# Second cross-attention: first columns and queries in halves, fillers moved, the exponential's table taken earlier

## The diff under test

Block C's first unit is started in halves of 256 columns. `transposes_x("C", 0)` and `project("q", "C", 0, 3)` are replaced by `columns_and_queries_c()`: after the same 66 fillers, tiles 0 and 1 are turned into one work bank and tiles 2 and 3 into the next (entries `xTh` 0 and 1 of the list, in place of `xT` and `q`). ScalarE copies each half. TensorE then waits for the experts' last SiLU, and for each half for its copy, and makes the queries of 256 columns in score banks 2 and 3; ScalarE copies each half to `qT`. New semaphores count these (`qh_mm`, `qh_act`).

In `maxima4` for block C, t = 0 waits for the first half of the queries, and t = 1 and later for both. The fillers ahead of t = 0 and those ahead of the query projection are gone; one filler stands ahead of t = 2 and one ahead of t = 3. `transposes_max("C", 0, ...)` has two fillers where it had seven. ScalarE takes one exponential of a single column, into a tile that nobody reads, right after the experts' last SiLU.

```diff
-    add("act", ("xT", "C", 0), ("q", "C", 0))
+    add("act", ("xTh", "C", 0), ("xTh", "C", 1))
...
+            def columns_and_queries_c():
+
+                for h in range(2):
+                    w = bank("xTh", "C", h)
+                    if h == 0:
+                        keep_warm(w, WARM_X["C", 0])
+                    for t in (2 * h, 2 * h + 1):
+                        pe.wait_ge(xn_ready, TB * LN["C", 0] + t + 1)
+                        m = pe.transpose(w[:, P * (t % 2):P * (t % 2) + P], xn[:, t, :], ident)
+                    m.then_inc(job_mm, 1)
+                pe.wait_ge(hid_act, 2 * FC + FC * E)
+                for h in range(2):
+                    after("xTh", "C", h)
+                    pe.matmul(ts[:, 2 + h, 0:2 * P], pack("wqC"), xT[:, 2 * P * h:2 * P * h + 2 * P],
+                              start=True, stop=True).then_inc(qh_mm, 1)
...
                     if t == 3:
                         pe.wait_ge(mx4_out, 1 if L == "A" else 3)
-                    elif L == "C":
-                        pe.wait_ge(hid_act, 2 * FC + FC * E)
+                if L == "C":
+                    if t >= 2:
+                        keep_warm(banks[0], 1)
+                    pe.wait_ge(qh_act, min(t, 1) + 1)
                 if t == 0:
-                    keep_warm(banks[0], 3)
-                    after("q", L, 0)
+                    if L == "A":
+                        keep_warm(banks[0], 3)
+                        after("q", "A", 0)
                     after("k", L)
...
-            transposes_x("C", 0)
-            project("q", "C", 0, 3)
+            columns_and_queries_c()
             for t in range(TB):
                 maxima4("C", t)
             transposes_x("C", 1)
-            transposes_max("C", 0, 7)
+            transposes_max("C", 0, 2)
...
-            take_xT("C", 0)
-            copy_out(qT[0][:, :], "q", "C", 0)
+
+            act.activation(table[:, :], col("zero"), ACT.Exp)
+            for h in range(2):
+                act.activation(xT[:, 2 * P * h:2 * P * h + 2 * P], job("xTh", "C", h)[:, 0:2 * P], ACT.Copy).then_inc(job_act, 1)
+            for h in range(2):
+                act.wait_ge(qh_mm, h + 1)
+                act.activation(qT[0][:, 2 * P * h:2 * P * h + 2 * P], ts[:, 2 + h, 0:2 * P], ACT.Copy).then_inc(qh_act, 1)
             act.wait_ge(x_moe, 2)
             normalize("C", 1)
```

More of the change, by code:

```diff
@@ L263, in build @@
         stats = sb("stats", [P, TB, 6])
+        table = sb("table", [P, 1])
         mv = sb("mv", [P, B, TB, 2])
@@ L355, in build @@
         slot_ready = sem("slot_ready")
+        qh_mm, qh_act = sem("qh_mm"), sem("qh_act")
         hid_mm, hid_act = sem("hid_mm"), sem("hid_act")
```

## The program it belongs to

```
x = x + tanh(g_xattn[0]) * cross_attention_0(layernorm(x), ctx, mask)
x = x + tanh(g_ffn[0])   * top2_experts(layernorm(x))
x = x + tanh(g_xattn[1]) * cross_attention_1(ctx, ctx, layernorm(x))
x = x + tanh(g_ffn[1])   * nested_self_attention(layernorm(x))
```

## Where the time went without the edit

| what | us |
|---|---|
| median of 3 runs | 269.83 |
| lowest and highest | 268.51, 270.94 |
| the profiled execution | 270.94 |
| its span, first to last instruction | 269.1 |
| TensorE busy | 245.3 (91%) |
| VectorE, ScalarE, POOL busy | 116.5, 100.6, 82.5 |
| fillers (L564), 190 matmuls | 53.1 |

### Profiler output for the unedited kernel

The page is one execution under the profiler, slowest core; times in us unless marked ns, Lnnn a source line. Parts: engine busy times, 40 slices in busy tenths (PEclk is TensorE's granted clock), DMA queues, the critical chain, the costliest instruction groups (busy, mean ns, idle before and its releaser), DMA issues.

```text
span 269.1 us, 4265 instructions
## 1 busy us (share of the span) xinstructions
PE 245.3 (91%) x1667; PEld 131.9 (49%) x1682; DVE 116.5 (43%) x360; ACT 100.6 (37%) x160; POOL 82.5 (31%) x104
## 2 busy tenths in 40 slices
PE   7789999999899799978999689999999879999984
PEld 2334434346449478866844242334343256237652
DVE  1856436034686102201209662365347742782111
ACT  0524533854181464344100407434830056101731
POOL 2551500004214777777721232000910064000000
PEclk9999999999979999999999979999999998999999
DMA  7999000002200221111042000000000000000011
GB/s 215 405 412 370 6 2 0 0 2 79 78 10 21 51 49 43 43 45 55 30 117 61 0 0 2 0 0 2 0 4 0 0 0 2 0 0 2 2 39 39
DMA packets 10876, 14.72 MB, mean 55 GB/s; under 512 B 1351, under 2 KB 7882, under 8 KB 10858
## 3 DMA queue, kind: packets, MB, share of 16 engines
q1 hardware_dynamic: 9168, 11.29, 11.8%
q0 software_dynamic: 1312, 2.40, 3.6%
q10 hardware_dynamic: 378, 0.78, 1.0%
HBM read 10.82 MB, written 3.93 MB: 55 GB/s over the span
## 4 chain that ended last, share of the span: by engine, by line
PE 74%; DVE 8%; ACT 6%; issue 4%; DMA 4%; POOL 3%; SPq 0%; ACTq 0%; POOLq 0%; DVEq 0%
PE wk L564 13%; PE ts L835 7%; PE wk L885 6%; PE wk L662 6%; PE ts L711 5%; PE wk L737 5%; PE wk L666 3%; DVE nmx L1254 3%; PE ts L714 3%; PE wk L593 3%; PE wk L752 2%; PE ts L701 2%; DMA pr<-xs_d,src_i 2%; DMA pk<-in_pk 2%; PE wk L582 2%
## 5 line engine op out<-in xcount | busy, mean ns | idle before, releaser
L564 PE MATMUL wk<-warm 128*128 128x512 bf16 x190 | 53.1, 404 | 4.6 <-DVE warm L1378 1.4
L1247 DVE TENSOR_REDUCE nmx<-wk 128x4 f32<-128x308 f32 (+1 forms) x62 | 33.3, 577 | 25.7 <-PE wk L666 19.4
L449 POOL TENSOR_TENSOR rstd<-ve,half 128x4 f32<-128x4 f32 (+1 forms) x8 | 9.7, 1208 | 96.0 <-DVE ve L1229 96.0
L564 PEld LDWEIGHTS wk<-warm 128*128 128x128 bf16 x205 | 19.1, 103 | 37.3 <-issue 10.7
L1097 ACT ACTIVATE pr<-ts 77x1024 f32<-77x1024 f32 x28 | 27.0, 1017 | 19.8 <-PE ts L714 10.3
L498 POOL DMA_INDIRECT pr<-xs_d,src_i x20 | 20.2, 1008 | 14.3 <-DVE unused L1487 8.5
L1164 ACT ACTIVATE pr<-ts,pk 128x320 f32<-128x320 f32 x32 | 16.6, 527 | 16.7 <-PE ts L835 16.5
L503 POOL DMA_INDIRECT y_d<-onT,dst_i x20 | 20.0, 998 | 6.4 <-issue 5.7
L885 PE MATMUL wk<-w,pr 128*128 128x128 f32 (+1 forms) x192 | 20.0, 278 | 0.0
L835 PE MATMUL ts<-pr,w 128*128 128x320 f32 x64 | 18.7, 435 | 1.3 <-ACT pr L1157 0.7
L885 PEld LDWEIGHTS wk<-w,pr 128*128 128x128 f32 (+1 forms) x192 | 18.4, 173 | 1.5 <-issue 1.2
(11 more groups left out here) (224 smaller groups left out, 378.0 us busy)
## 6 DMA issues: line engine op xcount, KB each, us to landing
w<-in_w SPq DMA_DIRECT2D x8, 512.0 KB, 11.5
y_d<-fill SPq DMA_DIRECT2D x1, 1024.0 KB, 11.6
xs_d<-xn SPq DMA_DIRECT2D x4, 256.0 KB, 2.6
y<-y_d SPq DMA_DIRECT2D x4, 256.0 KB, 3.6
pk<-in_pk SPq DMA_DIRECT2D x1, 928.0 KB, 8.6
bpk<-in_bpk SPq DMA_DIRECT2D x1, 517.0 KB, 6.8
x<-in_x SPq DMA_DIRECT2D x2, 256.0 KB, 5.6
sw<-in_sw SPq DMA_DIRECT2D x2, 256.0 KB, 7.9
```

The source lines that it names most:

```text
L564: m = pe.matmul(w, warm[:, 0:P], warm[:, :], start=True, stop=True)
L1247: v.tensor_reduce(dst, src, AX.X, ALU.max, negate=True).then_inc(job_dve, 1)
```

## On the chip

Faster: a run takes 1.0% less time than it did.

Over 16 executions of each, the changed kernel has a median of 267.24 us and the kernel before 269.81: ratio 0.9896 [0.9868, 0.9924] (the bracket is the 95% interval), 1.0% faster. Run once more beside other kernels it gave 0.9895 [0.9853, 0.9937]. 267.6 had been forecast.

The account below looks back on a forecast made before the run. Bound: one chain of waits, mostly TensorE, from 146 to 166 us. Terms 2.06 - 0.21 + 1.12 + 0.18 = 3.15 us gave 267.8, full-clock fillers (2.5 us) 267.3; forecast 267.6 us, own range 266.7 to 268.4, 8 in 10 265.9 to 269.6.

Parts of the forecast that it names:

- Step 1: Columns and queries in halves, no fillers ahead of the first maximum: first reduction starts 2.06 us sooner.
- Step 2: One filler ahead of the third and the fourth maximum: third reduction 0.21 us late, at worst 0.9, at best nothing.
- Step 3: Two fillers in place of seven ahead of the split maxima's transposes: 1.12 us saved, 0.45 if fillers ran at full clock.
- Step 4: Exponential table load moved into ScalarE's idle time ahead of the stage: 0.18 us saved, bounds 0 and 0.70.
- (b): More saved, the old clock fall being in most old runs and few new ones: 266.7 to 266.3 us; chance 0.18.
- (c): Hand-overs eat the halves' gain, first reduction stays at 152.41: 269.2 us; chance 0.04.
- (a): Clock falls in the new gap, half clock on query projection, first scores and maxima: 1.5 us lost, 269.1 us; chance 0.21.
- (d): Fewer fillers keep the clock low longer, through first scores and second batch's maxima: 10 us make 272.5 us; chance 0.05.

Follow-up runs that it names:

- e1: The changed kernel with whole 512-column copies and one query matmul again, no fillers put back; ratio 0.9947 [0.9915, 0.9979].
- e4: The changed kernel without the one filler ahead of the third and of the fourth maximum; ratio 0.9905 [0.9869, 0.9941].
- e2: The changed kernel with seven fillers in place of two ahead of the split maxima's transposes; ratio 0.9895 [0.9857, 0.9933], 266.01 us at full clock.
- e5: The kernel before with only two fillers in place of seven ahead of the split maxima's transposes; ratio 0.9989 [0.9946, 1.0032], 268.13 us at full clock.
- e3: The changed kernel without the early one-column exponential; ratio 0.9885 [0.9853, 0.9917], 266.36 us at full clock.
- e8: The kernel before with only the early one-column exponential added; ratio 0.9968 [0.9933, 1.0003], 267.58 us at full clock.

## Looking back

### Why the prediction was right

**Step 1** (2.06 us forecast): 1.94. VectorE is free at 149.91 (149.74 + 0.17), the first matmuls end at 149.92 (149.12 + 0.80), and the reduction starts at 150.05, behind the 0.14 us that the prediction takes from a matmul's end to the reduction. So the two come out even, within the 0.3 us that the prediction asked for, but it is TensorE that VectorE waits for, by some 0.13 us, and not its own statistics that are late next. The query half took 0.70 us with its hand-over (147.78 to the copy at 148.48) for 0.79. From the end of the first half's copy (148.86) to the maxima it was 0.26 and not 0.04 us. TensorE runs the second half's queries first, until 148.90, a term that the prediction's sum does not have; what the other 0.22 us are is not shown. e1 shows the split: 1.50 halves, 0.44 fillers.

**Step 2** (0.21 us lost): the third reduction follows the second by 1.58 in place of 1.35, 0.23 lost; e4 gives 0.25 back. The fourth hid its own, as said.

**Step 3** (1.12 us) was mis-sized as soon as one leaves that one trace. The lag behind the split fell from 1.27 to 0.06 us, but e2 and e5 show that this is the half clock alone: at full clock seven fillers cost nothing (a lag of 0.05), not the 0.45 that the prediction gave for it. The term that failed is the L582 transposes' 1.12 us, a duration at half clock; they take 0.66 at full clock, and a filler 0.22 (seven in 1.67 with the last one's tail) where 0.25 was used.

**Step 4** (0.18 us, bounds 0 to 0.70): 0.41, by e3 and e8. The bound was right, the choice too low: TensorE's matmuls were taken as strictly one group after another, and the rows show the next group starting among the last.

**Sum.** 3.15 for the profiled execution, measured 3.31 between the traces. At full clock 1.94 - 0.23 + 0 + 0.41 = 2.12 by the steps, against 2.09 by the times and 2.11 between the traces of e5 and of the changed kernel; 2.5 had been forecast, with the errors of steps 3 and 4 in opposite directions, and that these partly cancel is luck. The 267.6 us stand for a saving of about 2.2; the 2.57 of the medians lie between the measured 2.09 and 3.31.

**Rivals.** (b), that the fall of before is rare in the new kernel, may hold in part: in the nine traces of kernels with the halves this stage shows none, and of the four with whole columns three show one (before, e1, e8; not e5). No run was made to tell this from chance, and the medians do not establish it. (c) is out by e1. (a) appears once, in e1: about 10 us at 0.50 cost some 2.9 us, 0.29 for each where 0.47 had been taken from dense work. By its length that is also the fall of (d), which gave 4.7 us for 10 us; the loss was smaller than the 3.15 that the forecast counted on. That neither came in the nine traces with the halves does not show that they cannot occur there. Step 2's worst case came with it: the third reduction was 1.05 us late in e1 (2.40 after the second in place of 1.35), where 0.9 was given.

### What to carry to other kernels

Where a chain of hand-overs between three engines leads to one that then runs without a break, cut its first link in halves until the data is there about when that engine is free. Price fillers at the clock they ran at: ahead of a wait the seven here cost nothing at full clock and over a microsecond at half, so a saving read from one trace may be there in some executions only; compare executions whose whole span kept the full clock. Move a wait down to the instruction that needs it, and look for work already released (here the next projection) to put into the wait that is left.

### What the runs showed of the hardware

Matmuls of two groups on 32 rows each ran among one another (L732 from 161.38 beside L687 from 161.46 to 161.88), and a wait between the groups removed that: 0.67 us at the next scores. The transposes of four tiles took 0.66 us at a clock of 1.00 and 1.12 in the trace of before, where it was 0.68 and then 0.50. The query projection of 512 columns took 1.08 us at 1.00 in the changed kernel and 2.02 at 0.50 in e1, where the clock fell with no wait of TensorE longer than 1.31 us just ahead. A table load in ScalarE's idle time (128.40, 1.28 us) cost nothing that the chain shows.
